# A language-model tower on one core: gate look-ups moved ahead of the up projection, reordered queues, and early waits filled or split

## The diff under test

- `look_up(1, 0)` and `look_up(1, 1)` no longer wait for the low part of w_out; the first `mix` waits for it in two halves instead.
- The four `look_up_gate(1, g)` stand ahead of the first `ffn_up`, spread among the `mix` calls, with other banks (`gate_pair_of`, `turned_bank`), and their consumers on VectorE and ScalarE move accordingly.
- The row of zeros that is stored to DRAM lives in `xn_t` instead of `th`, so the first `looked_tanh` waits for no store; the first `turned_hi` does.
- TensorE runs 16, 7 and 2 unused matmuls in its first waits.
- The token ids are loaded behind the four table weights, and the one-hot matrices are made later on VectorE.

```diff
-        zero_row = th[0:1, 0, :]
+        zero_row = xn_t[0:1, 0, :, :].rearrange("p k t -> p (k t)").bitcast(f32)
+        idle_ops = zbuf[:, 1, 0:DM // 2].bitcast(f16)
...
         def gate_pair_of(n, g):
-            return (pm2 if g % 2 == 0 else py2)[:, :, :]
+            if n == 0:
+                return (pm2 if g % 2 == 0 else py2)[:, :, :]
+            return (py2 if g < TT - 1 else pm2)[:, :, :]
+
+        def turned_bank(t):
+            return py[t] if t < 2 else pf[0][:, t - 2, :]
...
@@ sync: loads @@
-            sp.dma_start(ids_bc, seq_ids[0:4, :].partition_broadcast(P)).then_inc(seq_in, 16)
             load_win(1)
             sp.dma_start(d_bc, ...).then_inc(d_in, 16)
             load_win(3)
+            sp.dma_start(ids_bc, seq_ids[0:4, :].partition_broadcast(P)).then_inc(seq_in, 16)
...
@@ scalar @@
             def looked_tanh(n, g):
                 act.wait_ge(z_ready, TT * n + g + 1)
-                if n == 0 and g == 0:
-                    act.wait_ge(zero_stored, 16 * (TAPS - 1))
...
             def turned_hi(t):
                 act.wait_ge(xn0_turned, t + 1)
+                if t == 0:
+                    act.wait_ge(zero_stored, 16 * (TAPS - 1))
...
+            looked_hi(0, 0)
             looked_tanh(0, 1)
-            looked_hi(0, 0)
...
             looked_hi(0, 3)
+            looked_tanh(1, 1)
             low_square(1)
-            looked_tanh(1, 1)
...
             turned_hi(2)
+            part_hi(8)
             turned_hi(3)
             looked_tanh(1, 3)
-            part_hi(8)
+            looked_hi(1, 0)
             part_hi(9)
-            looked_hi(1, 0)
             for p in range(NP):
                 quantise(0, p)
                 gelu(0, p)
                 if p < 3:
                     looked_hi(1, p + 1)
-                elif p == 4:
+                elif p == 6:
                     tanh(2, 0)
...
@@ vector @@
             tap_table(0)
             tap_lo(0)
+            gate_table(0)
+            tap_table(1)
             dve.wait_ge(seq_in, 16)
             ... (one-hot of both blocks)
-            gate_table(0)
-            tap_table(1)
...
+            looked_lo(0, 0)
             looked_silu(0, 1)
-            looked_lo(0, 0)
...
             looked_gate(0, 3)
+            looked_lo(0, 3)
             part_lo(1)
-            looked_lo(0, 3)
             looked_silu(1, 0)
+            looked_gate(1, 0)
             looked_silu(1, 1)
             part_lo(2)
+            looked_gate(1, 1)
             layer_stats(0, 0, 0)
...
             layer_stats(0, 0, 3)
+            turned_lo(2)
+            layer_norm(0, 0, 3)
             dve.wait_ge(low_reduced, 1)
             ... (tensor_reduce to low_sum)
-            turned_lo(2)
-            layer_norm(0, 0, 3)
             ... (low_flag)
+            looked_gate(1, 2)
             turned_lo(3)
             looked_silu(1, 3)
-            looked_gate(1, 0)
             part_lo(7)
-            part_lo(8)
-            part_lo(9)
+            looked_gate(1, 3)
             for p in range(NP):
                 act_lo(0, p)
-                if p < 3:
-                    looked_gate(1, p + 1)
-                    looked_lo(1, p)
-                elif p == 3:
-                    looked_lo(1, 3)
-                elif p == 4:
+                if p == 0:
+                    part_lo(8)
+                    looked_lo(1, 0)
+                elif p == 1:
+                    part_lo(9)
+                elif p < 5:
+                    looked_lo(1, p - 1)
+                elif p == 5:
                     add_taps(2, 0)
-                elif p == 6:
-                    add_taps(2, 1)
+            add_taps(2, 1)
...
@@ tensor @@
+            def keep_warm(count):
+                for _ in range(count):
+                    nc.tensor.matmul(pm[1], idle_ops[:, 0:P], idle_ops, start=True, stop=True)
+
+            pe.wait_ge(consts_done, 1)
+            keep_warm(16)
             pe.wait_ge(proj_in, 16)
             ... (projection)
+            keep_warm(7)
             pe.wait_ge(centred_done, 1)
             turn(py[1], centred).then_inc(centred_turned, 1)
+            keep_warm(2)
             table(0)
...
             def mix(n, t): ...
                 for k in range(KI):
+                    if looked and n == 0 and t == 0 and k % 4 == 0:
+                        pe.wait_ge(quad_lo, k // 4 + 1)
...
             def ffn_up(b, low): ...
                 if first:
                     pe.wait_ge(xn_lo_done, TT)
-                    pe.wait_ge(u_done, TT * LOOKED - 1)
...
-                    if first and j == 0 and p in (1, 2, 3):
-                        look_up_gate(1, p)
...
             def look_up_gate(n, g): ...
-                elif g == 0:
+                elif g < 2:
+                    pe.wait_ge(h_done, TT * n + g)
+                elif g == 2:
+                    pe.wait_ge(xn_lo_done, 2)
+                else:
                     pe.wait_ge(low_known, 1)
                     pe.wait_ge(h1_done, TT)
-                elif g == 1:
-                    pe.wait_ge(xn_lo_done, TT)
-                else:
-                    pe.wait_ge(h_done, TT * n + g - 1)
...
             for g in range(TT):
                 look_up(0, g)
                 look_up_gate(0, g)
-            pe.wait_ge(quad_lo, WOUT_QUADS)
             look_up(1, 0)
             look_up(1, 1)
+            look_up_gate(1, 0)
             pe.wait_ge(h_done, TT - 1)
             mix(0, 0)
+            look_up_gate(1, 1)
             mix(0, 1)
             turn_xn(0)
             look_up(1, 2)
             mix(0, 2)
             turn_xn(1)
             mix(0, 3)
+            look_up_gate(1, 2)
             turn_xn(2)
             look_up(1, 3)
             ... (low_reduced)
             turn_xn(3)
             ... (low_known, value_load)
-            look_up_gate(1, 0)
+            look_up_gate(1, 3)
```

More of the change, by code:

```diff
@@ L291, in _ @@
             sp.dma_start(tok_rows, tok).then_inc(rows_stored, 16)
-            sp.wait_ge(consts_done, 8)
+            sp.wait_ge(consts_done, 9)
             for j in range(1, TAPS):
@@ L342, in _ @@
         def _(pool):
+            nc.gpsimd.memset(idle_ops, 1.0).then_inc(consts_done, 1)
             nc.gpsimd.memset(ident[:, :], 0.0).then_inc(consts_done, 1)
@@ L349, in _ @@
             nc.gpsimd.iota(row_id[:, :], pattern=[[0, 1]], base=0, channel_multiplier=1).then_inc(consts_done, 1)
-            pool.wait_ge(consts_done, 7)
+            pool.wait_ge(consts_done, 8)
             nc.gpsimd.affine_select(out=ident[:, :], in_=ident[:, :], compare_op=ALU.not_equal, fill=1.0,
@@ L490, in _ @@
         def _(act):
-            act.wait_ge(consts_done, 2)
+            act.wait_ge(consts_done, 3)
             nc.scalar.activation(low_sq[:, 0:1], minus_half[:, :], ACT.Gelu_apprx_tanh)
@@ L562, in turned_hi @@
                 act.wait_ge(xn0_turned, t + 1)
-                nc.scalar.activation(xn_t[:, 0, :, t * P:(t + 1) * P], py[t % 2].rearrange("p (k t) -> p k t", k=KD), ACT.Copy,
+                if t == 0:
+                    act.wait_ge(zero_stored, 16 * (TAPS - 1))
+                nc.scalar.activation(xn_t[:, 0, :, t * P:(t + 1) * P], turned_bank(t).rearrange("p (k t) -> p k t", k=KD), ACT.Copy,
                                      scale=S_XN).then_inc(xn_hi_done, 1)
@@ L701, in _ @@
             nc.vector.tensor_scalar(centred, py[0][:, :], tab_mv[:, 0:1], None, ALU.subtract).then_inc(centred_done, 1)
-            dve.wait_ge(consts_done, 8)
+            dve.wait_ge(consts_done, 9)
             nc.vector.tensor_copy(row_id_f[:, :], row_id[:, :]).then_inc(onehot_made, 1)
@@ L766, in turned_lo @@
                 cols = slice(t * P, (t + 1) * P)
-                nc.vector.scalar_tensor_tensor(xn_t[:, 1, :, cols], py[t % 2].rearrange("p (k t) -> p k t", k=KD), S_XN, xn_t[:, 0, :, cols],
+                nc.vector.scalar_tensor_tensor(xn_t[:, 1, :, cols], turned_bank(t).rearrange("p (k t) -> p k t", k=KD), S_XN, xn_t[:, 0, :, cols],
                                                ALU.mult, ALU.subtract).then_inc(xn_lo_done, 1)
@@ L982, in _ @@
             mm.then_inc(proj_done, 1)
-            pe.wait_ge(consts_done, 8)
+            keep_warm(7)
+            pe.wait_ge(consts_done, 9)
             pe.wait_ge(centred_done, 1)
             turn(py[1], centred).then_inc(centred_turned, 1)
+            keep_warm(2)
             table(0)
@@ L1096, in turn_xn @@
                 pe.wait_ge(xn_done, t + 1)
-                if t >= 2:
-                    pe.wait_ge(xn_lo_done, t - 1)
-                else:
-                    pe.wait_ge(h_done, TT)
-                turn(py[t % 2], xn[:, t % 2, :]).then_inc(xn0_turned, 1)
+                if t < 2:
+                    pe.wait_ge(h_done, TT + 2)
+                else:
+                    pe.wait_ge(u_done, TT + 3)
+                turn(turned_bank(t), xn[:, t % 2, :]).then_inc(xn0_turned, 1)
             pe.wait_ge(onehot_made, 1 + 2 * LOOKED)
```

## The computation

```python
def tok(ids):                                       # [32, 256] -> [32, 256, 512]
    return rms_norm(einsum('bsd,ed->bse', rms_norm(emb[ids]) * norm_weight, proj_weight))

def attn(x):
    xi, gate = split(einsum('btc,dc->btd', x, w_in), 2, axis=-1)    # 1024 channels each
    xc = causal_depthwise_conv(xi, conv_w, taps=4) + conv_b
    return einsum('btd,cd->btc', silu(xc) * D * silu(gate), w_out)

def ffn(x):
    h = einsum('bsd,fd->bsf', x, W1)                                # 2048 wide
    a = gelu(clip(round(h / 0.1), -2**15, 2**15 - 1) * 0.1)
    return einsum('bsf,df->bsd', a, W2)

h = tok(x);  h = h + attn(layernorm(h));  h = h + ffn(layernorm(h))
```

## Where the time went without the edit

| | us |
|---|---|
| median of 3 runs (lowest, highest) | 1318.4 (1315.46, 1318.97) |
| the profiled execution, its own time | 1317.29 |
| its span | 1315.4 |
| TensorE busy in the span | 1281.4 (97%) |
| VectorE, ScalarE, GpSimd busy | 830.5, 602.4, 488.8 |
| TensorE in the window 0 to 160: busy | 128.4 |
| TensorE in the window 160 to 1315: busy | 1151.9 |
| granted TensorE clock over the span, as a share of full speed | 0.992 |

### Its profile

One profiled execution on the slowest core, in us unless ns is written; L12 is line 12 of the kernel. 1 busy time (PEld: TensorE's weight loads), 2 busy tenths in 40 slices (PEclk: granted clock), 3 DMA queues, 4 the chain that ended last, 5 costly groups with the idle time before them and its releaser, 6 DMA issues.

```text
span 1315.4 us, 15878 instructions
## 1 busy us (share of the span) xinstructions
PE 1281.4 (97%) x5854; PEld 577.9 (44%) x5854; DVE 830.5 (63%) x920; ACT 602.4 (46%) x622; POOL 488.8 (37%) x499
## 2 busy tenths in 40 slices
PE   6798899999999999999999999999999999999999
PEld 2343344444444444444444444444444444444444
DVE  4677775848666675856667585766848576663321
ACT  3577427263442727254362725436272634517051
POOL 1122453544524354452525354343435444340100
PEclk9899899999999999999999999999999999999999
DMA  9723594986949497794949779495958959480200
GB/s 375 292 78 114 165 253 162 237 239 164 282 112 255 169 231 224 183 261 124 288 134 232 212 203 275 105 250 171 262 169 220 258 129 279 136 222 0 48 16 33
DMA packets 242414, 248.75 MB, mean 189 GB/s; under 512 B 190675, under 2 KB 190803, under 8 KB 240342
## 3 DMA queue, kind: packets, MB, share of 16 engines
q0 software_dynamic: 45440, 163.60, 40.2%
q1 hardware_dynamic: 196950, 84.85, 28.4%
HBM read 183.63 MB, written 19.67 MB: 155 GB/s over the span
## 4 chain that ended last, share of the span: by engine, by line
PE 89%; DMA 3%; DVE 3%; ACT 2%; issue 1%; SPq 1%; POOL 0%; DVEq 0%; ACTq 0%
PE py L1048 32%; PE pf L1030 31%; PE pm L1003 24%; DMA tap_rows<-th 1%; PE pf L1066 1%; DMA h_t<-th 1%; DVE zbuf L778 0%; DMA h_t<-n_L_tok_proj_weight_dram 0%; ACT a_t L592 0%; DMA xn_t<-act 0%; PE py L981 0%; DVE w2t L734 0%; DVE zbuf L758 0%; ACT h_t L559 0%; ACT act L601 0%
## 5 line engine op out<-in xcount | busy, mean ns | idle before, releaser
L1030 PE MATMUL pf<-xn_t,w1t 128*128 128x512 f16 x2048 | 450.4, 382 | 9.6 <-ACT a_t L592 9.6
L1048 PE MATMUL py<-w2t,a_t 128*128 128x512 f16 x2048 | 444.6, 379 | 0.0
L1003 PE MATMUL pm<-wot,h_t 128*128 128x512 f16 x1536 | 334.5, 379 | 0.0
L1030 PEld LDWEIGHTS pf<-xn_t,w1t 128*128 128x128 f16 x2048 | 201.0, 98 | 256.2 <-ACT a_t L592 12.1
L823 DVE TENSOR_TENSOR a_t<-act,a_t 128x1024 f16<-128x1024 f32 x128 | 156.3, 1224 | 246.5 <-ACT act L601 246.5
L1048 PEld LDWEIGHTS py<-w2t,a_t 128*128 128x128 f16 x2048 | 200.4, 98 | 241.6
L778 DVE TENSOR_TENSOR zbuf<-zbuf,tapbuf 128x1024 f32<-128x1024 f32 x168 | 205.7, 1225 | 74.9 <-DMA tapbuf<-tap_rows,ids 71.2
L390 POOL DMA_INDIRECT tapbuf<-tap_rows,ids x168 | 200.0, 1191 | 97.4 <-DVE zbuf L778 54.9
L1003 PEld LDWEIGHTS pm<-wot,h_t 128*128 128x128 f16 x1536 | 150.3, 98 | 181.0
L575 ACT ACTIVATE th<-zbuf 128x1024 f32<-128x1024 f32 x56 | 59.0, 1053 | 252.0 <-DVE zbuf L778 154.0
L592 ACT ACTIVATE a_t<-pf 128x1024 int16<-128x1024 f32 x128 | 130.5, 1020 | 86.4 <-PE pf L1030 86.4
(11 more groups left out here) (116 smaller groups left out, 549.9 us busy)
## 6 DMA issues: line engine op xcount, KB each, us to landing
out_dram<-out_sb SPq DMA_DIRECT2D x64, 256.0 KB, 7.2
a_t<-in_L_ffn_W_dram SPq DMA_DIRECT2D x6, 1024.0 KB, 6.1
w1t<-in_L_attn_w_in_dram SPq DMA_DIRECT2D x4, 1024.0 KB, 16.4
tapbuf<-tap_rows,ids POOLq DMA_INDIRECT x168, 6.6
h<-in_L_attn_conv_w_dram SPq DMA_DIRECT2D x1, 2048.0 KB, 12.6
a_t<-in_L_attn_w_out_dram SPq DMA_DIRECT2D x2, 1024.0 KB, 24.3
tap_rows<-w2t SPq DMA_DIRECT2D x4, 512.0 KB, 12.2
xn_t<-act SPq DMA_TRANSPOSE x120, 5.0
```

The lines of the kernel that those rows point to most:

```text
L1003: mm = nc.tensor.matmul(pm[t % 2][:, :], h_t[:, s, k, t * P:(t + 1) * P], wot[:, w, k, :], start=(k == 0 and s == w), stop=(k == KI - 1 an ...
L1030: mm = nc.tensor.matmul(pf[p % 2][:, j, :], w1t[:, w, k, cols], xn_t[:, s, k, :], start=(k == 0 and w == s), stop=(k == KD - 1 and (w, s) ...
L1048: mm = nc.tensor.matmul(py[t % 2][:, :], a_t[:, s, k, tile], w2t[:, w, k, :], start=(k == 0 and s == w), stop=(k == KF - 1 and (s, w) == p ...
```

## Forecast, written ahead of the run

TensorE, nearly always busy past 160 us, was taken as the bound. Starting block 1's mix near 120 instead of 144.35 us gains 24 us; a 3 us stall and under 1 us of early gains leave net 21: 1297 us, range 1290 to 1306.

## On the chip

New time over old: 0.9856, so faster.

| | before | after |
|---|---|---|
| median, us | 1318.3 (1315.46 to 1318.97) | 1298.8 (1297.6 to 1299.81) |
| profiled execution, its own time / its span | 1317.29 / 1315.4 | 1297.6 / 1295.8 |
| TensorE busy over the span | 1281.4 (97%) | 1280.8 (99%) |
| first `mix` begins | 66.27 | 56.49 |
| first `ffn_up` begins | 99.47 | 92.04 |

The ratio is 0.9856, with a 95% interval of [0.9838, 0.9874]: 19.5 us less. The starts come from TensorE's timeline in both traces. The span is 19.6 us shorter, and all but 0.2 us of it stands in the first 166 us, ahead of the first `ffn_down`. (The table of before gives 128.4 us for TensorE's busy time up to 160 us; the right sum is 1281.4 - 1151.9 = 129.5.)

What follows compares the result with a forecast made beforehand.

Steps and rivals of the forecast that it cites:

- Only what lies ahead of `mix` of block 1 counts: Whole kernel: TensorE is busy 1151.9 of 1155 us past 160 us, so bringing the 144.35 us start forward shortens the end.
- The first mix at about 57 us: Block 1 look-ups: without the 7.9 us idle and with 7 us of matmuls for 9.5, mix starts near 57, not 66.3.
- The removed wait of ScalarE for the stored zeros: Ahead of the first mix: ScalarE no longer waits 2.62 us for the stored zeros, named among reasons for the earlier start.
- gives back some 2 us: Before the first ffn_up: VectorE takes three gate products of 1.2 us and sets layer statistics; start about 92, not 99.5.
- The up phase falls from 44.9 to about 28 us: First ffn_up: with gates ahead, ScalarE needs 3 to 4 us a pair, so it takes about 28 us, ending near 120.
- the rest that the gates would take away: First ffn_up beyond 27.6 us of matmuls: gate look-ups (2.6), waits for ScalarE (9.4) and lowered clock (a group at 6.52).
- A stall of 3 us in the third mix of block 1: At mix(1, 2): tile (2, 1) taps are gathered only after (2, 0) is added; VectorE waits before statistics, stalling 3 us.
- the 21 us forecast: Whole kernel: the net gain after the stall and the small early gains, giving 1297 us.
- The early matmuls and the reordered loads give under 1 us: Start of the kernel: the early matmuls and reordered loads were claimed to give under 1 us.

## Looking back

### Why the prediction was right

The main cause of the 19.5 us: TensorE reaches its steady work 19.4 us sooner (first down phase at 145.63 us for 165.07). Two reasons carry it. The look-ups of block 1 no longer wait for the low part of w_out: with that wait alone moved, the old kernel took 1309.0 us for 1318.6, and with it alone put back the new one took 1308.2 us for 1298.8. And the first up phase shrank from 44.9 to 27.6 us, in three parts that the runs show one by one:

- 6.3 us were a circle. ScalarE's next round waited for VectorE's gate product; that stood behind the low part of the activation, which waited for ScalarE. A round took 6.4 us and takes 3.9 now. With the gate product put ahead on VectorE, and nothing else changed in the old kernel, the phase took 38.5 us and the kernel 1311.0 us for 1318.6.
- 2.6 us are the three gate look-ups themselves. They now run ahead of the phase, so this part is moved and not saved.
- 8.3 us come from the additions and the tanh for the first tile of block 2, which now stand one and two groups later. With them back at the fifth group, the new kernel's phase took 36.0 us. Since `mix` of block 1 was then 4.2 us shorter, about half of this part is a net gain.

The prediction was 1297 us, in 1290 to 1306; it took 1298.8.

- Only what lies ahead of `mix` of block 1 counts, and it comes off the end. Right: from the start of the first down phase to the end both kernels take 1150 us.
- The first mix at about 57 us, after a removed wait of 7.9 us and the slow clock behind it. Right: 56.49. The 9.8 us are the wait of 7.9 us and 2.5 us of slow clock behind it, less 0.9 us for a gate look-up that now stands ahead of the mix. The removed wait of ScalarE for the stored zeros, which the prediction names beside them, has at most 0.5 us in it: with the halved wait alone the old kernel reached its first mix at 55.60 us. The granted clock of 50 to 60 us was 0.59 before (0.50, the lower level of 1.2 GHz, from 54 us on) and is 1.00 now (2.4 GHz). The Trainium skill (TensorE: Matmul & The Clock Gate, section "Wait — 56ns, not 53.3ns?") gives 215.7 ns from start to start for 512 columns at 2.4 GHz, and 426.7 ns at 1.2 GHz. The trace agrees: 24 matmuls in 5.18 us, 216 ns each, at the high level, and the first four behind the old wait in 1.68 us, 420 ns each, at the low one.
- VectorE takes on gate products and gives back some 2 us, so the up phase starts at about 92. Right in size: 92.04, with 2.4 us given back. VectorE is the smaller part of it. TensorE now waits 2.00 us for the first normalised tile and 0.90 us further on, but before it waited 2.0 us in this stretch too, so 0.9 us is new; two more gate look-ups, 1.7 us of TensorE's own work, are the rest. With the wait for w_out put back, the first mix moved by 7.5 us and the up phase by 6.7, so 0.8 us of the removed wait is hidden by VectorE's work.
- The up phase falls from 44.9 to about 28 us once the gates stand ahead. Right in size (27.63), and in part by luck. The gates account for the circle and the look-ups, 8.9 of the 17.3 us. The prediction counts the last long wait for ScalarE (4.95 us) and the slow group behind it with the rest that the gates would take away; but with only the gate product put ahead that wait was still 4.95 us. It goes because the additions and the tanh of block 2 stand later (8.3 us), a part of the change that the prediction does not name as a cause.
- A stall of 3 us in the third mix of block 1. Right in place and size: 3.38 us. The reason given was the wait for gathered taps, and that was wrong. VectorE shows no wait for a gather there. It first idles 2.93 us for ScalarE's last activation, which stands behind the tanh for block 2, and then works through three additions (126.58 to 130.46), a silu and a gate before it reads the mix:

```profile
125.43 1.22 DVE L834 TENSOR_TENSOR a_t<-act,a_t 128x1024 f16<-128x1024 f32 x1 [2.93 <-ACT act L612]
126.58 3.88 DVE L789 TENSOR_TENSOR zbuf<-zbuf,tapbuf 128x1024 f32<-128x1024 f32 x3
130.37 1.22 DVE L794 SCALAR_TENSOR_TENSOR zbuf<-th,zbuf 128x1024 f32<-128x1024 f32 x1
131.69 1.22 DVE L800 TENSOR_TENSOR zbuf<-gbuf,zbuf 128x1024 f32<-128x1024 f32 x1
132.83 0.68 DVE L810 SCALAR_TENSOR_TENSOR h<-pm,resid 128x512 f32 x1
```

  With the additions cut to 64 columns the stall fell to 0.75 us. With them left whole, but the additions and the tanh of the tile before put back at the fifth group, `mix` of block 1 began 7.6 us later and VectorE read its first product only 5.2 us later, and the stall was 0.91 us. So the additions are 2.6 of its 3.4 us, and it hangs on how early the mix begins as well.
- What the sum left out is the clock behind this stall: the next 48 matmuls took 12.22 us for 10.52, and the granted clock was 0.71 from 132 to 136 us. These 1.7 us account for the distance between the 21 us forecast and the 19.6 us by which the span fell.
- The early matmuls and the reordered loads give under 1 us. Right, and it is nearly nothing. The projection's eight matmuls took 3.70 us for 5.19, but the one-hot matrices are now made behind the second table, and the look-ups start at 31.33 us where they started at 31.41. The two parts were not run apart, so it stays open what either is worth by itself.

Open too is how much of the 5.2 us given back in block 1 can be had. Two attempts on the new kernel, with the statistics of block 1 put ahead of the additions (1311.1 us) and with the additions narrowed to 64 of 1024 columns (1301.2 us), took away the stall or most of it and met a later one, at TensorE's third down tile, of 13.6 and 4.5 us; the second time is not to be told from 1298.8 us, with a spread of 1298.0 to 1307.0. In the changed kernel VectorE has read the first down tile at 157.2 us, 2.2 us before the third tile needs its bank (145.63 and two tiles of 6.9 us), so an `ffn_down` 5 us earlier would have waited there for about 3 us, if VectorE's own times had stayed (an estimate from these figures).

### What to carry to other kernels

Where two in-order queues feed each other round by round, compare a round's length with the busiest engine's own work in it (here 6.4 us against 3.9): if it is longer, look for the operation that stands behind a wait which it does not need, and put it ahead. A shorter phase meets the next engine's backlog: add up that engine's queue up to its next hand-over before counting the gain as whole, and count the slow clock that can follow a wait that is left (up to 2.9 us here). When a stall is moved by reordering, follow the gathers and loads that the moved work releases.

### What the runs showed of the hardware that was not expected

- The same gather, 128 gate rows of tile (2, 1), took under 6.2 us from issue to use in the changed kernel (133.18 to 139.35), but 11.2 us (137.16 to 148.38) with the statistics first and 10.8 us (132.19 to 142.95) with the narrowed additions. In all three it was issued right behind three tap gathers, 4 to 5 us after the first of them, so the order on GpSimd does not tell them apart. In the two slow cases the core's DMA engines, busy throughout, moved 138 and 154 GB/s from 140 to 144 us, where those of the changed kernel moved 263 GB/s from 136 to 140 us. What slowed them was not tested.
- What a wait of TensorE cost in slow clock did not follow its length. In the kernel before, 2.80 us of wait was followed by 1.7 us of lost pace, 4.95 us by 2.9 and 7.88 us by 2.5; in the changed kernel 3.38 us was followed by 1.7 us, and the same 3.38 us in the run with the wait for w_out put back by 1.3. A wait of 13.60 us (statistics first) cost 2.9 us, and one of 3.27 us (old kernel, halved wait alone) cost nothing, as did those of 2.00 and 0.91 us.
- The granted clock is shown as 1.00 for the first 10 us in both traces, though the projection's eight matmuls took 5.19 us before and 3.70 us behind the added ones.
